# Two adjacency-attention layers on one core: x is turned by VectorE instead of TensorE, and five engine orders are rewritten

## The chip, the cores and the metric

The kernel runs on one core of a Trainium2 chip. A core has engines that each work through a list of instructions of their own: TensorE (PE; its weight loads are listed as PEld), VectorE (DVE), ScalarE (ACT), GpSimd (POOL) and SyncE (SP), which here issues the DMAs. They wait for one another by semaphores. The metric is the device time of one execution in microseconds (us), as the median of several runs; a shorter time is better.

## The reference

128 graphs of 128 nodes with 384 features go through two layers of attention with 12 heads of 32, each followed by a residual and a layer norm, all in float32:

```
# layer 0
q, k, v = x @ Wq.T, x @ Wk.T, x @ Wv.T + bv          # 12 heads of 32
scores = einsum(q, k) * 384 ** -0.5 + (adj + adj)
scores = where(any(scores != 0, -1), scores, -inf)    # rows of zeros are left out
x = layernorm(x + (softmax(scores) @ v) @ Wo.T + bo)
# layer 1
q, k, v = x @ Wq + bq, x @ Wk + bk, x @ Wv + bv
scores = einsum(q, k) / sqrt(32) + beta * adj
scores = where(adj > 0, scores, -9e15)
x = layernorm(x + softmax(scores) @ v)
```

## The kernel before

**Tiling.** The graphs are taken two at a time, 64 pairs. A step is a small function with a layer, a pair `q` and often a graph `g` of the pair: project_qk, project_v, scores, attend and so on. Projections are made with operands split in two parts: `hi` is the value rounded to fp32r, `lo` the rest, and split_product makes three matmuls (L407, L408, L409) for each of three chunks of 128 features. They need x turned, with features on the partitions.

**How x gets there.** load_x (SP, L238) loads a pair into `x_in`; transpose_x (PE, L383 to L392, the matmul is L390) turns one graph of it with three matmuls against the identity into a PSUM bank; high_xT (ACT, L725) rounds that to `xT_hi`, and low_xT (DVE, through low_part, L1146) subtracts to `xT_lo`. residual0 (POOL, L1464) adds the bias `bo` to `x_in` and writes `x_bo`, which add_residual0 (DVE) uses later.

**Layer 0.** After scores (PE, L458) negate (DVE, L1124) writes `neg_s` with the row maximum, exps (ACT, L806) makes the exponentials and row sums, fold_scores0 (POOL, L1487 and L1490) adds the scores up in `flip0`, abs_max and inverse_sums0 (DVE, L1173 to L1212) find rows of zeros and the factors, normalise0 (POOL, L1514, three instructions) applies them, flip_probs (DVE, L1140) turns the 32x32 blocks of the probabilities back into the buffer `flip0`, and spread_probs (SP, L291) moves them with four DMAs into `prob0T`, from which attend (PE, L474) multiplies by v. fold_scores0 of the next group waits for these DMAs (probT_loaded), since it writes the same buffer. Layer 1 has the same chain without fold and normalise, with a buffer of its own.

**PSUM.** Four banks hold scores, four are a ring for all other products; the table RING_USERS says in which order its users take the banks, and each waits for the last reader of its bank. scores waits before each of its first four matmuls for the reader of that one bank.

**The order of the work.** Nothing plans it at run time. Each engine has three lists written out by hand: first() for the fill, body(r, n) for a pair n together with other steps of pairs n-5 to n+2, and last() for the drain. Bodies 3 to 7 are written out, a loop of 27 turns runs two bodies each, 8 to 61, and last() ends pairs 62 and 63 and what is behind. In the bodies `m1` is the pair n-1, `p1` the pair n+1, and so on. An engine works in the order of its list and stands still at an unmet wait. Before the lists POOL makes `bq1s` (L1539) from a small DMA; DVE's low_weights (L1083) splits the first weights.

The lines that count for a step that is moved are these, in fold_scores0 and flip_probs:

```
pool.wait_ge(neg_done[0], q.count(H, g, H))
pool.wait_ge(probT_loaded[0], q.count(16 * NB, g, 0))
...
dve.wait_ge(probn_done, q.count(C, g, C))
dve.wait_ge(probT_loaded[layer], q.count(16 * NB, g, 0))
```

## Time and profile before

| | |
|---|---|
| median of 3 runs | 2112.15 us (2110.04 to 2113.02) |
| the profiled execution: time, span | 2112.39 us, 2110.6 us |
| mean granted clock of TensorE | 0.989 of full speed |
| busy share PE, PEld, DVE, ACT, POOL | 97, 91, 86, 89, 78% |
| DMA: mean rate, share of the 16 engines | 130 GB/s, 53.6% |
| pairs: fill until 109.45 us, 59 bodies until 1975.20, drain until 2110.60 | |

The span is the profiled stretch on the core; the execution's own time is 1.8 us longer. The end of the fill is taken as the first scores group of pair 3 on PE, and the end of the bodies as the end of the loop, so that 1865.75 us hold the 59 bodies. A matmul's duration in the trace runs from its start to its modelled end, which lies under the next ones; the distance from start to start is what it takes of PE. For a waiting engine the trace gives the idle time in brackets and the instruction or DMA that ended it.

### The profile page before, as it was taken

How to read it: one execution, taken by the hardware profiler on the slowest of the kernel's cores; microseconds unless marked ns; L12 is line 12 of the kernel's file. 1: busy time of each engine (PE TensorE's matmuls, PEld its weight loads, DVE VectorE, ACT ScalarE, POOL GpSimd, SP SyncE). 2: the span in 40 equal slices, each digit the busy share in tenths (PEclk: the TensorE clock that was granted, in tenths of full speed). 3: DMA queues.
4: the chain of work that ended last, by engine and by line, in shares of the span. 5: the costliest groups of instructions: out<-in, count | busy, mean ns of one | idle time of the engine just before them, and what ended most of it. 6: DMA issues, size and time to landing. Idle time of an engine off the chain costs nothing.

```text
span 2110.6 us, 86803 instructions
## 1 busy us (share of the span) xinstructions
PE 2045.8 (97%) x23808; PEld 1923.4 (91%) x23808; DVE 1815.6 (86%) x8324; ACT 1887.0 (89%) x7816; POOL 1641.5 (78%) x2187
## 2 busy tenths in 40 slices
PE   6899999999999999999999999999999999999985
PEld 5889999999999999999999999999999999999974
DVE  4588988988888988988988988988988888988885
ACT  4589999999999999999999999999999999999886
...
GB/s 140 76 101 129 143 132 125 139 132 130 135 134 129 137 131 131 139 130 129 140 130 130 139 132 127 141 131 127 140 133 125 140 133 127 137 133 128 128 128 106
DMA packets 225438, 274.19 MB, mean 130 GB/s; under 512 B 25680, under 2 KB 225360, under 8 KB 225360
## 3 DMA queue, kind: packets, MB, share of 16 engines
q1 hardware_dynamic: 225360, 273.26, 53.6%
...
## 4 chain that ended last, share of the span: by engine, by line
PE 88%; issue 3%; POOL 3%; DMA 2%; DVE 2%; SPq 1%; ACT 0%; POOLq 0%; DVEq 0%; ACTq 0%
PE r_bank L407 22%; PE r_bank L408 21%; PE r_bank L409 21%; PE s_bank L458 10%; PE r_bank L474 8%; PE r_bank L390 2%; DMA prob0T<-flip 2%; PE r_bank L400 2%; PE r_bank L486 2%; SPq L291 1%; POOL prob L1514 1%; DVE flip L1140 1%; POOL flip L1487 1%; DVE neg_s L1124 0%; DMA prob1T<-stage 0%
## 5 line engine op out<-in xcount | busy, mean ns | idle before, releaser
L806 ACT ACTIVATE prob<-neg_s,heads 128x128 f32<-128x128 f32 x3072 | 1192.1, 395 | 10.6 <-DVE heads L1124 9.2
L806 ACT ACTIVATION_READ_ACCUMULATOR prob<-neg_s,heads 128x1 f32 x3072 | 598.2, 195 | 0.0
L1514 POOL TENSOR_TENSOR prob<-prob,heads 128x512 f32<-128x512 f32 x384 | 389.8, 1043 | 101.4 <-DVE heads L1212 101.3
L407 PE MATMUL r_bank<-xT_hi,w_hi 128*128 128x256 f32 x1152 | 357.2, 310 | 7.7 <-DVE w_lo L1083 4.3
L1487 POOL TENSOR_TENSOR flip<-neg_s 128x768 f32<-128x768 f32 x128 | 235.8, 1842 | 163.5 <-DMA prob0T<-flip 163.5
L1124 DVE CUSTOM_DVE_ANT_0 neg_s<-s_bank,bias 128x128 f32<-128x128 f32 x1536 | 333.8, 286 | 23.1 <-PE s_bank L458 19.2
L1124 DVE CUSTOM_DVE_ANT_0 neg_s<-s_bank,adj 128x128 f32<-128x128 f32 x1536 | 334.0, 286 | 9.1 <-PE s_bank L458 7.0
L407 PE MATMUL r_bank<-x1T_hi,w_hi 128*128 128x256 f32 x1152 | 330.8, 287 | 2.1 <-DVE x1T_lo L1146 2.1
L408 PE MATMUL r_bank<-xT_lo,w_hi 128*128 128x256 f32 x1152 | 327.6, 284 | 0.0
L409 PE MATMUL r_bank<-xT_hi,w_lo 128*128 128x256 f32 x1152 | 327.3, 284 | 0.0
L408 PE MATMUL r_bank<-x1T_lo,w_hi 128*128 128x256 f32 x1152 | 324.9, 282 | 0.0
L409 PE MATMUL r_bank<-x1T_hi,w_lo 128*128 128x256 f32 x1152 | 324.8, 282 | 0.0
L1124 DVE DVE_READ_ACCUMULATOR2_ANT heads<- 128x1 f32 x3072 | 256.3, 83 | 0.0
L407 PEld LDWEIGHTS r_bank<-xT_hi,w_hi 128*128 128x128 f32 x1152 | 219.4, 190 | 36.1 <-ACT k1T L764 10.1
L1140 DVE STREAM_TRANSPOSE flip<-prob 128x1536 f32<-128x1536 f32 x128 | 227.4, 1776 | 20.0 <-POOL prob L1514 17.5
L1140 DVE STREAM_TRANSPOSE stage<-prob 128x1536 f32<-128x1536 f32 x128 | 225.4, 1761 | 4.3 <-DMA prob1T<-stage 4.3
L407 PEld LDWEIGHTS r_bank<-x1T_hi,w_hi 128*128 128x128 f32 x1152 | 217.8, 189 | 3.6 <-issue 3.4
L408 PEld LDWEIGHTS r_bank<-xT_lo,w_hi 128*128 128x128 f32 x1152 | 220.5, 191 | 0.0
L409 PEld LDWEIGHTS r_bank<-xT_hi,w_lo 128*128 128x128 f32 x1152 | 219.9, 191 | 0.0
L408 PEld LDWEIGHTS r_bank<-x1T_lo,w_hi 128*128 128x128 f32 x1152 | 218.0, 189 | 0.0
L409 PEld LDWEIGHTS r_bank<-x1T_hi,w_lo 128*128 128x128 f32 x1152 | 217.5, 189 | 0.0
L1448 POOL TENSOR_TENSOR norm<-norm,neg_half 128x1 f32<-128x1 f32 x256 | 143.7, 561 | 21.3
...
## 6 DMA issues: line engine op xcount, KB each, us to landing
prob0T<-flip SPq DMA_DIRECT2D x512, 192.0 KB, 3.6
prob1T<-stage SPq DMA_DIRECT2D x512, 192.0 KB, 3.6
x_in<-in_x_dram SPq DMA_DIRECT2D x128, 192.0 KB, 3.3
out_dram<-y SPq DMA_DIRECT2D x128, 192.0 KB, 2.4
adj<-in_adj_dram SPq DMA_DIRECT2D x256, 64.0 KB, 2.7
...
```

What stands on the lines that cost most here:

```text
L390: mm = pe.transpose(ring(f"xt{g}")[:, c * P:(c + 1) * P], x_in[q.parity][:, g, c * P:(c + 1) * P], ident[:])
L407: pe.matmul(dst, a_hi(c), b_hi(c), start=(c == 0), stop=False)
L408: pe.matmul(dst, a_hi(c), b_lo(c), start=False, stop=False)
L409: mm = pe.matmul(dst, a_lo(c), b_hi(c), start=False, stop=(c == C - 1))
L458: mm = pe.matmul(s_bank[j][:, c * N:(c + 1) * N], qT[layer][q.parity][rows, c, m], kT[layer][q.parity][rows, c, m], start=True, stop=True)
L474: mm = pe.matmul(ring(name)[HD * j:HD * (j + 1), c * N:(c + 1) * N], v[layer][q.parity][:, g, f], probT[layer][:, :, HC * c + j, :], start ...
L806: act.activation(prob[layer][:, h, :], neg_s[layer][:, h, :], ACT.Exp, bias=neg_max[layer][:, h:h + 1], scale=-1.0, accum_out=row_sum[laye ...
L1124: dve.tensor_tensor_reduce(neg_s[layer][:, h, :], s_bank[b][:, (h // HC) * N:(h // HC + 1) * N], (adj0, bias1)[layer][q.parity][:, g, :], ...
L1140: dve.transpose(flip[layer].rearrange("p (j h b) -> p h j b", j=NB, h=H), prob[layer][:].rearrange("p h (j a) -> p h j a", j=NB)).then_inc ...
L1448: pool.tensor_tensor(rstd[layer][g][:], var_eps[layer][g][:], neg_half[:], ALU.pow).then_inc(rstd_steps[layer], 1)
L1487: pool.tensor_tensor(fold_a, neg_s[0][:, :, 0:N // 2], neg_s[0][:, :, N // 2:N], ALU.add).then_inc(fold_steps, 1)
L1514: pool.tensor_tensor(prob[0][:, hs, :], prob[0][:, hs, :], inv_sum0[:, hs].unsqueeze(2).to_broadcast([P, HC, N]), ALU.mult).then_inc(probn ...
```

## The change

- transpose_x and its users of the PSUM ring are gone. load_q (SP) loads each pair with four DMAs into one buffer `x_q`, in runs of 96 elements; flip_x (DVE) turns the 32x32 blocks of one graph with one instruction into `xT` in SBUF; high_xT (ACT) and low_xT, which is now POOL's, read `xT` with a step of 32 elements. The features come in a permuted order, so the rows of layer 0's Wq, Wk and Wv are loaded in that order too, by four DMAs each; those of Wq and Wk are issued by ACT ahead of its other work.
- x is loaded a second time, straight into `x_bo`, and residual0 adds the bias in place.
- scores waits once a group, for the whole group before, and project_qk waits for the `lo` part only in its first of six products.
- The lists of all five engines are written in another order, in first(), body() and last().

The core of the diff:

```diff
-RING_USERS = ["g0_4", "v1_1", "v0_1", "x1t0", "g0_5", "x1t1", "xt0", "pv0_0",
-              "pv1_0", "xt1", "g1_0", "g1_1", "ot_0", "g0_0", "g1_2", "g1_3",
-              "g1_4", "wo_0", "pv1_1", "pv0_1", "g0_1", "g1_5", "g0_2", "g0_3",
-              "ot_1", "wo_1", "v0_0", "v1_0"]
+RING_USERS = ["v0_1", "g1_0", "v1_0", "g1_1", "wo_0", "g1_2", "g1_3", "pv1_1",
+              "ot_1", "g1_4", "g1_5", "pv0_1", "g0_0", "wo_1", "g0_1", "g0_2",
+              "v0_0", "g0_3", "x1t0", "v1_1", "g0_4", "pv1_0", "x1t1", "g0_5",
+              "ot_0", "pv0_0"]
 RING = 4
-assert len(RING_USERS) % RING == 0
 BANK = {name: i % RING for i, name in enumerate(RING_USERS)}
...
         def _(sp):
+            def load_q(q):
+                if q.valid():
+                    sp.wait_ge(xflip_done, q.count(1, 0, 0))
+                    for i in range(NB):
+                        sp.dma_start(x_q[HD * i:HD * (i + 1), :, :],
+                                     x[bass.ds(2 * q.index(), 2)].rearrange("g (j a) d -> a (g j) d", j=NB)[:, :, QD * i:QD * (i + 1)]
+                                     ).then_inc(xq_loaded, 16)
+
             def load_x(q):
                 if q.valid():
-                    b = q.parity
-
-                    sp.wait_ge(xt_done, q.plus(-2).count(1, 1, 1))
-                    sp.wait_ge(x_bo_done, q.plus(-2).count(1, 1, 1))
+                    sp.wait_ge(y0_done, q.plus(-2).count(1, 1, 1))
                     for g in range(2):
-                        sp.dma_start(x_in[b][:, g, :], x[bass.ds(2 * q.index() + g, 1)].rearrange("g (j a) d -> a j (g d)", j=NB)
-                                     ).then_inc(x_loaded[b], 16)
...
+            def load_rows(i):
+                for k in range(NB):
+                    sp.dma_start(w_stage[i][HD * k:HD * (k + 1), :, :],
+                                 wts[i][QD * k:QD * (k + 1), :].rearrange("(c b) o -> b c o", c=C)).then_inc(w_loaded[i], 16)
+
+
+            load_q(Pair(0, 0))
+            load_rows(WV0)
             for layer, b_ in enumerate((bv0, bv1)):
...
             def body(r, off):
                 n = Pair(r, off)
-                m5, m4, m3, m2, m1, p1, p2 = (n.plus(-5), n.plus(-4), n.plus(-3), n.plus(-2), n.plus(-1), n.plus(1), n.plus(2))
-
-                spread_probs(1, m4, 1)
-                load_adj0(p1)
+                m5, m4, m3, m1, p2 = (n.plus(-5), n.plus(-4), n.plus(-3), n.plus(-1), n.plus(2))
+
+                load_q(p2)
                 spread_probs(0, m1, 1)
-                load_adj1(m2)
                 store(m5, 1)
                 spread_probs(1, m3, 0)
+                load_adj0(p2)
+                store(m4, 0)
                 spread_probs(0, n, 0)
-                load_x(p2)
-                store(m4, 0)
+                load_adj1(m1)
+                load_x(n)
+                spread_probs(1, m3, 1)
...
-            def transpose_x(q, g, r):
-                if q.valid():
-                    pe.wait_ge(*last_read(read, BANK[f"xt{g}"], r))
-                    read[BANK[f"xt{g}"]] = (xt_lo_done, q.off, 1, g, 1)
-                    pe.wait_ge(x_loaded[q.parity], q.loads(2))
-                    for c in range(C):
-                        mm = pe.transpose(ring(f"xt{g}")[:, c * P:(c + 1) * P],
-                                          x_in[q.parity][:, g, c * P:(c + 1) * P], ident[:])
-                    mm.then_inc(xt_done, 1)
...
                     pe.wait_ge(*last_read(read, BANK[name], r))
                     read[BANK[name]] = (g_out[layer], q.off, 3, 0, j + 1)
 
-                    pe.wait_ge(lo_done[layer], q.count(1, 1, 1))
+                    if j == 0:
+                        pe.wait_ge(lo_done[layer], q.count(1, 1, 1))
...
                     m = slice(g * N, (g + 1) * N)
+                    pe.wait_ge(*last_read(s_read, 0, r))
+                    s_read[0] = (neg_done[layer], q.off, H, g, H)
                     for h in range(H):
                         c, j = divmod(h, HC)
-                        if c == 0:
-
-                            pe.wait_ge(*last_read(s_read, j, r))
-                            s_read[j] = (neg_done[layer], q.off, H, g, C * (j + 1))
...
-                m4, m3, m2, m1, p1, p2 = (n.plus(-4), n.plus(-3), n.plus(-2), n.plus(-1), n.plus(1), n.plus(2))
+                m4, m3, m2, m1, p1 = (n.plus(-4), n.plus(-3), n.plus(-2), n.plus(-1), n.plus(1))
 
                 scores(0, n, 0, r)
-                transpose_x(p1, 1, r)
+                project_v(0, n, 1, r)
                 project_qk(1, m2, 0, r)
+                project_v(1, m2, 0, r)
                 project_qk(1, m2, 1, r)
-                transpose_out1(m4, 0, r)
-                project_qk(0, p1, 0, r)
+                project_out0(m1, 0, r)
...
         @block.scalar
         def _(act):
+            def load_rows(i):
+                for k in range(NB):
+                    act.dma_start(w_stage[i][HD * k:HD * (k + 1), :, :],
+                                  wts[i][QD * k:QD * (k + 1), :].rearrange("(c b) o -> b c o", c=C)).then_inc(w_loaded[i], 16)
+
+            load_rows(WQ0)
+            load_rows(WK0)
+
             def high_weights(*which):
                 for i in which:
-                    act.wait_ge(w_loaded[i], 16)
+                    act.wait_ge(w_loaded[i], 16 * (NB if i in (WV0, WQ0, WK0) else 1))
                     act.activation(w_hi[i][:], w_stage[i], ACT.Copy).then_inc(w_hi_done[i], 1)
 
+            def rows_xT(g):
+                return xT[:, :, g * N:(g + 1) * N].rearrange("p c (j a) -> p c a j", j=NB)
+
             def high_xT(q, g):
                 if q.valid():
-                    act.wait_ge(xt_done, q.count(1, g, 1))
+                    act.wait_ge(xflip_done, q.count(1, g, 1))
                     if g == 0:
                         act.wait_ge(v_done[0], q.count(1, 0, 0))
                         act.wait_ge(g_done[0], q.count(3, 0, 0))
-                    act.activation(xT_hi[:, :, g * N:(g + 1) * N],
-                                   ring(f"xt{g}")[:, 0:D].rearrange("p (c n) -> p c n", c=C), ACT.Copy
-                                   ).then_inc(xt_hi_done, 1)
+                    act.activation(xT_hi[:, :, g * N:(g + 1) * N].rearrange("p c (a j) -> p c a j", j=NB), rows_xT(g), ACT.Copy).then_inc(xt_hi_done, 1)
...
 
-            def low_xT(q, g):
-                if q.valid():
-                    if g == 0:
-                        dve.wait_ge(v_done[0], q.count(1, 0, 0))
-                    m = slice(g * N, (g + 1) * N)
-                    low_part(xT_lo[:, :, m], f"xt{g}", xT_hi[:, :, m], xt_hi_done, xt_lo_done, q, g)
+            def flip_x(q, g):
+                if q.valid():
+                    dve.wait_ge(xq_loaded, q.count(8 * NB, 1, 8 * NB))
+                    dve.wait_ge(xt_lo_done, q.plus(-1).count(1, g, 1))
+                    dve.transpose(xT[:, :, g * N:(g + 1) * N].rearrange("p c (j a) -> p c j a", j=NB),
+                                  x_q[:, g * NB:(g + 1) * NB, :].rearrange("p j (c b) -> p c j b", c=C)
...
                         pool.wait_ge(small_loaded, 16 * 4)
                         pool.wait_ge(const_done, 1)
                     pool.wait_ge(x_loaded[b], q.loads(2))
-                    pool.wait_ge(y0_done, q.plus(-2).count(1, 1, 1))
                     for g in range(2):
-                        pool.tensor_tensor(x_bo[b][:, g, :], x_in[b][:, g, :], bo_row[:], ALU.add
+                        pool.tensor_tensor(x_bo[b][:, g, :], x_bo[b][:, g, :], bo_row[:], ALU.add
                                            ).then_inc(x_bo_done, 1)
...
+            def low_xT(q, g):
+                if q.valid():
+                    pool.wait_ge(xt_hi_done, q.count(1, g, 1))
+                    if g == 0:
+                        pool.wait_ge(v_done[0], q.count(1, 0, 0))
+                        pool.wait_ge(g_done[0], q.count(3, 0, 0))
+                    m = slice(g * N, (g + 1) * N)
+                    pool.tensor_tensor(*(t.rearrange("p c (a j) -> p c a j", j=NB) if i != 1 else t.rearrange("p c (j a) -> p c a j", j=NB)
+                                        for i, t in enumerate((xT_lo[:, :, m], xT[:, :, m], xT_hi[:, :, m].bitcast(F32)))), ALU.subtract
+                                      ).then_inc(xt_lo_done, 1)
...
-                m5, m4, m3, m2, m1 = (n.plus(-5), n.plus(-4), n.plus(-3), n.plus(-2), n.plus(-1))
-
-                late_x1(m3, 0)
-                make_bias1(m3, 1)
+                m4, m2, m1, p1 = (n.plus(-4), n.plus(-2), n.plus(-1), n.plus(1))
+
                 residual1(m4, 0)
-                inverse_std(1, m5, 1)
-                residual0(n, r)
+                normalise0(m1, 1)
+                residual0(m1, r)
+                make_bias1(m2, 0)
+                inverse_std(1, m4, 0)
+                low_xT(p1, 0)
+                low_xT(p1, 1)
                 fold_scores0(n, 0)
-                inverse_std(1, m4, 0)
+                inverse_std(0, m1, 0)
                 normalise0(n, 0)
-                late_x1(m3, 1)
-                make_bias1(m2, 0)
-                inverse_std(0, m1, 0)
+                late_x1(m2, 0)
+                residual1(m4, 1)
+                make_bias1(m2, 1)
                 inverse_std(0, m1, 1)
-                residual1(m4, 1)
+                inverse_std(1, m4, 1)
+                late_x1(m2, 1)
                 fold_scores0(n, 1)
-                normalise0(n, 1)
```

What moves on TensorE, at the end of a body and the start of the next (`prob0T` and `v_1`, `prob1T` and `v_0` are attend of the two layers, `k0T,q0T` scores of layer 0, `x1T_hi` a projection of layer 1; in brackets the semaphores that are waited for). Before:

```order
L390 MATMUL r_bank<-ident,x_in 128x128 [waits x_loaded_1,v_out_0]
L390 MATMUL r_bank<-ident,x_in 128x128 x2
L474 MATMUL r_bank<-prob0T,v_1 32x128 [waits probT_loaded_0,v_out_0,x1t_lo_done]
L474 MATMUL r_bank<-prob0T,v_1 32x128 x11
L474 MATMUL r_bank<-prob1T,v_0 32x128 [waits probT_loaded_1,v_out_1,g_out_0]
L474 MATMUL r_bank<-prob1T,v_0 32x128 x11
L458 MATMUL s_bank<-k0T,q0T 128x128 [waits neg_done_1,g_out_0]
L458 MATMUL s_bank<-k0T,q0T 128x128 [waits neg_done_1] x3
L458 MATMUL s_bank<-k0T,q0T 128x128 x8
L390 MATMUL r_bank<-ident,x_in 128x128 [waits x_loaded_1,x1t_lo_done]
L390 MATMUL r_bank<-ident,x_in 128x128 x2
L407 MATMUL r_bank<-x1T_hi,w_hi 128x256 [waits x1t_lo_done,xt_lo_done]
```

After:

```order
L489 MATMUL r_bank<-ident,o1T 128x128 [waits o1t_out,g_out_0]
L489 MATMUL r_bank<-ident,o1T 128x128 x2
L477 MATMUL r_bank<-prob0T,v_1 32x128 [waits probT_loaded_0,v_out_0,o1t_out]
L477 MATMUL r_bank<-prob0T,v_1 32x128 x11
L461 MATMUL s_bank<-k0T,q0T 128x128 [waits neg_done_1,g_out_0]
L461 MATMUL s_bank<-k0T,q0T 128x128 x11
L411 MATMUL r_bank<-w_hi,xT_hi 128x384 [waits xt_lo_done,y1_att_done]
L412 MATMUL r_bank<-w_lo,xT_hi 128x384
```

The two groups of L390 are gone; scores has one wait ahead of twelve matmuls where it had four waits; the product behind it is now project_v of the same pair's second graph, and attend of layer 1 stands elsewhere.

On POOL, in a body between normalise0 of a pair's second graph and the fold of the next pair (`norm_1` rows are inverse_std, `bias` rows make_bias1, L1464 and L1458 residual0, L1487 and L1492 the fold, L1506 residual1). Before, normalise0 stands at the end of the body before this, and then come:

```order
L1499 TENSOR_TENSOR x_late<-x_0,bv_row 128x384 [waits y1_done,x1_done]
L1475 TENSOR_SCALAR mask<-adj 128x128 [waits bias1_steps,adj1_loaded,neg_done_1]
L1477 TENSOR_SCALAR adj<-adj,beta_col 128x128
L1480 TENSOR_TENSOR bias_0<-adj,mask 128x128 [waits bias1_steps]
L1506 TENSOR_TENSOR y_0<-y_0,x_late 128x384 [waits late_done,y1_att_done]
L1445 TENSOR_SCALAR norm_1<-norm_1 128x1 [waits rstd_steps_1,norm_stats_1,x2_done]
L1448 TENSOR_TENSOR norm_1<-norm_1,neg_half 128x1 [waits rstd_steps_1]
L1452 TENSOR_SCALAR norm_1<-norm_1 128x1 [waits rstd_steps_1]
L1464 TENSOR_TENSOR x_bo<-x_in,bo_row 128x384 [waits y0_done,x_loaded_1]
L1464 TENSOR_TENSOR x_bo<-x_in,bo_row 128x384
L1487 TENSOR_TENSOR flip<-neg_s 128x768 [waits probT_loaded_0,neg_done_0]
L1490 TENSOR_TENSOR flip<-flip 128x384 [waits fold_steps]
```

After:

```order
L1519 TENSOR_TENSOR prob<-prob,heads 128x512 [waits inv0_steps]
L1519 TENSOR_TENSOR prob<-prob,heads 128x512 x2
L1458 TENSOR_TENSOR x_bo<-x_bo,bo_row 128x384 [waits x_loaded_1]
L1458 TENSOR_TENSOR x_bo<-x_bo,bo_row 128x384
L1469 TENSOR_SCALAR mask<-adj 128x128 [waits bias1_steps,adj1_loaded,neg_done_1]
L1471 TENSOR_SCALAR adj<-adj,beta_col 128x128
L1474 TENSOR_TENSOR bias_0<-adj,mask 128x128 [waits bias1_steps]
L1440 TENSOR_SCALAR norm_0<-norm_0 128x1 [waits rstd_steps_1,norm_stats_1,x2_done]
L1443 TENSOR_TENSOR norm_0<-norm_0,neg_half 128x1 [waits rstd_steps_1]
L1447 TENSOR_SCALAR norm_0<-norm_0 128x1 [waits rstd_steps_1]
L1483 TENSOR_TENSOR xT_lo<-xT,xT_hi 128x3x128 [waits g_done_0,v_done_0,xt_hi_done]
L1483 TENSOR_TENSOR xT_lo<-xT,xT_hi 128x3x128 [waits xt_hi_done]
```

The two low_xT (L1483) stand right ahead of the fold (L1492, the next row), with one make_bias1, one inverse_std and residual0 between them and normalise0 (L1519).

On POOL at the start, from bq1s to the first fold. Before:

```order
L1539 TENSOR_SCALAR bq1s<-bqk 128x3 [waits small_loaded]
L1464 TENSOR_TENSOR x_bo<-x_in,bo_row 128x384 [waits x_loaded_0,y0_done,const_done,small_loaded]
L1464 TENSOR_TENSOR x_bo<-x_in,bo_row 128x384
L1464 TENSOR_TENSOR x_bo<-x_in,bo_row 128x384 [waits y0_done,x_loaded_1]
L1464 TENSOR_TENSOR x_bo<-x_in,bo_row 128x384
L1487 TENSOR_TENSOR flip<-neg_s 128x768 [waits probT_loaded_0,neg_done_0]
```

After:

```order
L1546 TENSOR_SCALAR bq1s<-bqk 128x3 [waits small_loaded]
L1483 TENSOR_TENSOR xT_lo<-xT,xT_hi 128x3x128 [waits g_done_0,v_done_0,xt_hi_done]
L1483 TENSOR_TENSOR xT_lo<-xT,xT_hi 128x3x128 [waits xt_hi_done]
L1458 TENSOR_TENSOR x_bo<-x_bo,bo_row 128x384 [waits x_loaded_0,const_done,small_loaded]
L1458 TENSOR_TENSOR x_bo<-x_bo,bo_row 128x384
L1492 TENSOR_TENSOR flip<-neg_s 128x768 [waits probT_loaded_0,neg_done_0]
```

The low_xT of pair 0 now stand behind bq1s, and residual0 of the second pair is no longer ahead of the first fold.

## Rows read from the trace of the kernel before

**Rows 1.** The page: busy time of each engine, share of the span, instructions.

```profile
PE 2045.8 (97%) x23808; PEld 1923.4 (91%) x23808; DVE 1815.6 (86%) x8324; ACT 1887.0 (89%) x7816; POOL 1641.5 (78%) x2187
```

**Rows 2.** Windows: length; busy PE, PEld, DVE, ACT, POOL; PEclk, DMA share, GB/s.

```profile
395.98:1975.20 1579.22, 1579.22 (x18609) 1492.78 (x18605) 1415.05 (x6501) 1464.98 (x6100) 1275.32 (x1701) 1.00 0.55 133
...
109.45:1975.20 1865.75, 1862.62 (x21899) 1760.09 (x21903) 1665.61 (x7664) 1725.50 (x7192) 1499.69 (x1996) 1.00 0.55 132
1975.20:2110.60 135.40, 100.46 (x1195) 88.44 (x1186) 95.16 (x426) 101.75 (x414) 88.05 (x133) 0.91 0.49 119
```

**Rows 3.** Timeline of layer 0's chain: start, length, instruction [idle before, releaser].

```profile
1008.17 1.84 POOL L1487 TENSOR_TENSOR flip<-neg_s 128x768 f32<-128x768 f32 x1 [1.43 <-DMA prob0T<-flip]
...
1010.09 1.01 POOL L1490 TENSOR_TENSOR flip<-flip 128x384 f32<-128x384 f32 x1
...
1012.18 0.17 DVE L1212 SCALAR_TENSOR_TENSOR heads<-heads 128x12 f32<-128x12 f32 x1
...
1012.49 3.04 POOL L1514 TENSOR_TENSOR prob<-prob,heads 128x512 f32<-128x512 f32 x3
...
1015.65 1.78 DVE L1140 STREAM_TRANSPOSE flip<-prob 128x1536 f32<-128x1536 f32 x1 [0.28 <-POOL prob L1514]
...
1017.46 3.05 SPq L291 DMA_DIRECT2D prob0T<-flip  x4
...
1023.63 1.84 POOL L1487 TENSOR_TENSOR flip<-neg_s 128x768 f32<-128x768 f32 x1 [1.19 <-DMA prob0T<-flip]
```

**Rows 4.** Groups of 395.98 to 1975.20 (busy, mean ns, idle before): the fold.

```profile
L1487 POOL TENSOR_TENSOR flip<-neg_s 128x768 f32<-128x768 f32 x100 | 184.4, 1844 | 115.8 <-DMA prob0T<-flip 115.8
```

**Rows 5.** Timeline of TensorE: a scores group in mid-body, and the loop's head.

```profile
1011.28 0.95 PE L458 MATMUL s_bank<-k0T,q0T 32*128 32x128 f32 x24
1012.16 0.39 PE L407 MATMUL r_bank<-xT_hi,w_hi 128*128 128x256 f32 x1
...
1026.53 0.49 PE L390 MATMUL r_bank<-ident,x_in 128*128 128x128 f32 x3
1026.95 0.86 PE L474 MATMUL r_bank<-prob0T,v 128*32 128x128 f32 x24
...
1028.39 1.19 PE L458 MATMUL s_bank<-k0T,q0T 32*128 32x128 f32 x24
1029.52 0.55 PE L390 MATMUL r_bank<-ident,x_in 128*128 128x128 f32 x3
1029.82 0.36 PE L407 MATMUL r_bank<-x1T_hi,w_hi 128*128 128x256 f32 x1
```

**Rows 6.** Groups of 395.98 to 1975.20: what is replaced, and its nearest rows.

```profile
L1464 POOL TENSOR_TENSOR x_bo<-x_in,bo_row 128x384 f32<-128x384 f32 x100 | 99.4, 1015 | 0.0
...
L760 ACT ACTIVATE q0T<-r_bank 128x256 f32<-128x256 f32 x150 | 57.8, 386 | 4.6
L760 ACT ACTIVATE k0T<-r_bank 128x256 f32<-128x256 f32 x150 | 57.0, 380 | 32.3 <-PE r_bank L409 31.1
L1146 DVE TENSOR_TENSOR xT_lo<-r_bank,xT_hi 128x384 fp32r<-128x384 f32 x101 | 56.3, 558 | 26.7 <-ACT xT_hi L725 25.3
...
L725 ACT ACTIVATE xT_hi<-r_bank 128x384 fp32r<-128x384 f32 x100 | 48.9, 489 | 8.8 <-PE r_bank L390 7.0
```

**Rows 7.** Timeline of POOL: start of make_bias1 and end of inverse_std.

```profile
1016.59 0.66 POOL L1475 TENSOR_SCALAR mask<-adj 128x128 f32<-128x128 f32 x1
...
1019.80 0.27 POOL L1452 TENSOR_SCALAR norm<-norm 128x1 f32<-128x1 f32 x1 [0.21 <-POOL norm L1448]
```

**Rows 8.** Waits of SP's queue, 395.98 to 1975.20: total us, times, longest.

```profile
SPq L289 <- PE r_bank L474: 277.7, 50, 6.1
```

**Rows 9.** Timeline of the start: TensorE's first projection, POOL's first own work.

```profile
10.23 0.55 PE L407 MATMUL r_bank<-xT_hi,w_hi 128*128 128x256 f32 x1 [4.33 <-DVE w_lo L1083]
...
16.94 0.26 POOL L1539 TENSOR_SCALAR bq1s<-bqk 128x3 f32<-128x3 f32 x1 [15.28 <-DMA bqk<-in_L_gnn_bk_dram]
```

**Rows 10.** Line L1487 from 0 to 130 us: ns, first and last start.

```profile
L1487 POOL TENSOR_TENSOR flip<-neg_s x7: 1816/1829/1849, 25.1 to 121.8; 128x768 f32<-128x768 f32 x7
```

More of the change, by code:

```diff
@@ L1541, in first @@
             def first():
[L1542 removed]
+                q0, q1, q2, q3 = (Pair(0, k) for k in range(4))
+                low_xT(q0, 0)
+                low_xT(q0, 1)
                 residual0(q0, 0)
[L1544 removed]
                 fold_scores0(q0, 0)
                 normalise0(q0, 0)
+                low_xT(q1, 0)
+                low_xT(q1, 1)
                 fold_scores0(q0, 1)
                 normalise0(q0, 1)
[L1549 removed]
@@ L1577, in last @@
-                make_bias1(z3, 0)
-                make_bias1(z3, 1)
+                z0, z1, z2, z3, z4, z5 = (Pair(LOOP_N, PAIRS - 1 - k - LOOP_N) for k in range(6))
+                make_bias1(z3, 0)
+                normalise0(z2, 1)
+                residual1(z5, 0)
+                residual0(z2, LOOP_N)
+                low_xT(z0, 0)
+                low_xT(z0, 1)
+                make_bias1(z3, 1)
+                fold_scores0(z1, 0)
+                inverse_std(1, z5, 0)
+                normalise0(z1, 0)
```

796 lines of the change are left out of this document (389 added, 407 removed).

## Prediction

> **What bounds the kernel now.** I read the page first, for the busy time of each engine [rows 1]: TensorE (PE) is busy for 2045.8 of 2110.6 us, VectorE (DVE) and ScalarE (ACT) for 86 and 89%, GpSimd (POOL) for 78%. The average hides three stages, so the second view is the table of windows [rows 2]: after a fill that ends at 109.45 come 1865.75 us in which 59 bodies run (31.62 us for one pair of graphs), and a drain of 135.40. In the 25 turns of two pairs between 395.98 and 1975.20 PE is busy for the whole 1579.22 us at a granted clock of 1.00 (of the two levels the higher, 2.4 GHz), and ACT and DVE are idle for 114 and 164 of them. So the first bound is PE's own stream, 31.58 us a pair, and an instruction taken from it there saves its slot.
>
> The third view, the timeline, shows a second bound close behind. Layer 0's attention closes a ring: fold (L1487, L1490) on POOL, maximum and inverse (L1173 to L1212) on DVE, normalise (L1514) on POOL, flip (L1140) on DVE, four DMAs (L291) issued by SyncE (SP), and the next fold, which overwrites the buffer that the DMAs read [rows 3]. One round goes from 1008.17 to 1023.63 = 15.46 us. Leaving out the small gaps that other work makes in it, I estimate 15.4 at the least from these rows; two rounds make a pair, so the ring cannot go much under 30.8 us a pair. The fold waits for the DMA in every round, 115.8 us in 100 rounds [rows 4]: the ring is nearly tight already.
>
> **The change, part by part.**
>
> *Transposes leave PE.* Six matmuls of L390 a pair go, in two groups of three. By the starts in the timeline [rows 5] the first group holds PE from 1026.53 to 1026.95 = 0.42 us, the second from 1029.52 to 1029.82 = 0.30: 0.72 us a pair, and the work behind follows without a gap. PE then needs 31.62 − 0.72 = 30.90 us a pair. That is 0.1 above the ring's 30.8, and with two bounds so close a delay in either is not always absorbed. I take 0.65 of the 0.72, 59 × 0.65 = 38.4 us; the ends are 42.5 (PE alone decides) and 59 × 0.1 = 6 (the ring at 31.5).
>
> *VectorE turns x instead.* low_xT (L1146, 558 ns [rows 6]) leaves DVE and flip_x comes. Its 128x384 are a quarter of L1140's 128x1536, which takes 1.78 us [rows 3]: 0.44 us if it scales, and hardly above 0.56 with a fixed part. Two of each a pair: DVE gains or loses some 0.25 us, beside 164/50 = 3.3 us free a pair. Taken as nothing; were that gone, DVE would be late for the flip in the ring.
>
> *ACT reads SBUF.* high_xT (L725, 489 ns, from PSUM) now reads in steps of 32 elements. The nearest row with steps is k0T, which reads PSUM in steps of four elements and takes 380 ns, against 386 for q0T read in order [rows 6]. ACT is busy for 1464.98/50 = 29.3 us a pair, so under PE's 30.90 there are 1.6 left; even twice the time for both, +1.0, stays hidden. Nothing.
>
> *The subtraction goes to POOL.* Two low_xT a pair, reading xT in steps of 128 bytes, stand between normalise and the next fold. No POOL row reads in such steps. The nearest, TENSOR_TENSOR 128x384, takes 1015 ns [rows 6]; I take twice that, 2.03, as the upper end, and the row itself as the lower. POOL is busy for 1275.32/50 = 25.5 us a pair, 27.5 after, no bound by itself. In the ring it matters: from normalise at 1012.49 to the next fold at 1023.63 there are 11.14 us [rows 3], and POOL must put there normalise 3.04, residual0 2.03, make_bias1 with an inverse_std 3.48 (1016.59 to 1020.07 [rows 7]), and two low_xT of c each: 8.55 + 2c. That is free up to c = 1.3. At 1.015 it leaves 0.56 us. I take 1.015, since operation and size are the same.
>
> Here the Trainium skill speaks against the change. "GPSIMD Engine Reference", section "Performance pitfalls for Q7 kernels", says that a GpSimd kernel that reads SBUF at more than 8 bytes a step pays about 2.9 cycles an element instead of 1.9. By it low_xT would take some 1.5 us, an estimate from that page and the row of 1015 ns; no row here shows whether it holds for this operation.
>
> *One wait a scores group, fewer in project_qk.* A group of scores in mid-body takes 1011.28 to 1012.16 = 0.88 us with the same four waits that stand in the loop's first group, 1028.39 to 1029.52 = 1.13 [rows 5]. Since 0.88 is had with the waits, I give their removal nothing; were the 0.25 at the loop's head all theirs, it would be 27 × 0.25 = 6.8 us, which the range takes in. The one wait is for the twelfth head of the group before; the fourth of the old waits asked for that too, so nothing starts more than three matmuls later.
>
> *More DMAs on SP.* 24 a pair become 28: load_q's four. Four issues take 3.05 us [rows 3]; SP waits for PE alone for 277.7/50 = 5.6 us a pair [rows 8], which covers them. load_q stands right ahead of spread_probs(0, m1, 1), which is in the ring, and waits for flip_x, DVE's first work in the body; that spread waits for a normalise (3.04) and a flip (1.78) still to come. If flip_x were late, the spread would be as late. The second load of x, to x_bo, is issued half a body before residual0 wants it, against the 6.2 us from the first issue of four DMAs to their landing [rows 3]. Nothing.
>
> *Start.* PE's first projection starts at 10.23, behind w_lo; POOL's first own work is bq1s at 16.94, behind a small DMA [rows 9]. In the new order low_xT of pair 0 stands behind bq1s on POOL, and the first projection waits for it: 16.94 + 0.26 + 2 × 1.015 = 19.2, 9 us later. The first fold came at 25.1 with residual0 of pair 1 (2.03) ahead of it, which is moved away: 7 us later. Then the fill goes by the ring: seven folds from 25.1 to 121.8, 16.1 apart [rows 10]; at 15.4 six rounds give back 4. Fill and drain lie between 0 (the ring gives back all) and +12 (nothing back, the longer ends of the orders); I take +5.
>
> **Sum.** 2112.4 (the profiled execution's own time, 0.24 above the median of the runs) − 38.4 + 5 = **2079 us**, 31.0 a pair.
>
> **Rivals.** *A, the ring takes the bound.* low_xT costs some 1.5 on POOL, half as much again as the row of its size, or flips and DMAs of the ring queue behind new work. 2 × 1.5 − 2.59 = 0.4 us more in one of two rounds: 31.2 a pair, up to 31.5: 2112.4 − 59 × (0.4 … 0.1) + 5 = 2094 to 2111. For it: the fold's wait in every round. Against it: PE waits for nothing in the loop, so the ring of before fits in 31.58 with something to spare. By the skill's rule the time is this rival's lower end, 2094.
>
> *B, slower.* The subtraction on POOL costs 2.03, twice its plain row. The ring grows by 2 × 2.03 − 2.59 = 1.5 to 32.3 a pair, PE waits for probabilities and xT_lo, and the time is 2112.4 + 59 × 0.65 + 5 = 2156. It decides from c = 1.7, where 30.8 + 2c − 2.59 reaches 31.62. For it: no POOL row reads in such steps. Against it: the fold reads runs of 64 out of 128 elements and takes 1844/768 = 2.4 ns an element, no more than plain rows at 1015/384 = 2.6.
>
> *C, more is gained.* The whole 0.72, the loop head's 0.25 and a fill that is no later: 2112.4 − 42.5 − 6.8 = 2063; with a shorter drain (PE works 100.46 of its 135.40 us [rows 2]) some 10 less.
>
> *D, the time stays.* PE waits elsewhere for as long as the transposes took, because the five new orders meet less well: 2112 ± 4. PE's loop without waits speaks for the old orders; of the new ones no row speaks.
>
> **How the numbers follow.** Forecast 0.57 (2068 to 2090), A 0.20, C 0.10 (2053 to 2067), B 0.09 (2115 to 2156), D 0.04. The range takes in A whole and C nearly whole, 2054 to 2110; B and most of D are left out. What a measurement can tell from no change is 0.2%, 4.2 us. Faster by more: forecast, C and most of A, 0.83; the same: D's middle and A's tail, 0.05; slower: B and D's upper side, 0.12.
>
> **What would show it.** Right: no transpose of x on PE, PE busy for over 98% of the loop at 30.9 to 31.1 us a pair, low_xT on POOL at 1.0 to 1.1 us, a first projection at 19 to 20, and the fold's wait for its DMA under 1 us a round. Wrong: PE with waits on ACT or DVE in the loop (A or B, told apart by low_xT's duration), a fold with no wait ahead of it because POOL is late itself (B), or a fill longer than 125 us.

## The result, and the profile after

| | before | after |
|---|---|---|
| median of the runs | 2112.09 us (4 runs, 2110.04 to 2113.02) | 2125.39 us (4 runs, 2122.73 to 2127.11) |
| the profiled execution, its span | 2112.39, 2110.6 us | 2122.73, 2120.9 us |

The ratio is 1.0061 with an interval of 1.0049 to 1.0072: the changed kernel is 13 us slower, where 33 us faster had been forecast.

The page of the changed kernel, busy time by engine, to be read against [rows 1]:

```profile
PE 2023.5 (95%) x23424; PEld 1879.7 (89%) x23424; DVE 1811.5 (85%) x8324; ACT 1922.1 (91%) x7816; POOL 1788.5 (84%) x2315
```

TensorE has 384 matmuls fewer and 22 us less busy time, POOL 147 us more. Where the time stands shows when both traces are cut at the same work: the first scores group of pair 3 ends the fill, the first one of pair 61 ends 58 bodies. Windows of the kernel before, cut there (length; busy PE, PEld, DVE, ACT, POOL; PEclk, DMA share, GB/s):

```profile
0.00:109.45 109.45, 82.71 (x723) 74.90 (x723) 54.85 (x236) 59.74 (x211) 53.80 (x59) 0.92 0.39 106
109.45:1944.40 1834.95, 1831.82 (x21546) 1730.82 (x21546) 1637.97 (x7535) 1696.69 (x7071) 1474.82 (x1962) 1.00 0.55 132
1944.40:2110.60 166.20, 131.26 (x1543) 117.71 (x1539) 122.80 (x555) 130.57 (x535) 112.92 (x167) 0.92 0.51 122
```

And of the changed kernel:

```profile
0.00:113.59 113.59, 73.86 (x687) 67.73 (x687) 54.43 (x234) 60.81 (x205) 62.87 (x69) 0.95 0.46 113
113.59:1946.08 1832.49, 1816.35 (x21201) 1694.03 (x21202) 1634.03 (x7533) 1727.36 (x7069) 1608.47 (x2081) 1.00 0.59 145
1946.08:2120.90 174.82, 133.29 (x1540) 117.93 (x1536) 123.08 (x558) 133.96 (x544) 117.15 (x167) 0.90 0.50 122
```

The fill is 4.1 us longer, the end 8.6. The 58 bodies take 31.595 us a pair where they took 31.637: the 0.72 us that left TensorE bought nothing. The granted clock is 1.00 in both loops, so it is not the clock. What took TensorE's place stands in the chain of work that ended last, by engine (a name with a q is the engine's queue of instructions, and `issue` is time for which the profile shows no wait). Before the change:

```profile
PE 88%; issue 3%; POOL 3%; DMA 2%; DVE 2%; SPq 1%; ACT 0%; POOLq 0%; DVEq 0%; ACTq 0%
```

After it, by engine and by line:

```profile
POOL 61%; issue 24%; DMA 4%; POOLq 3%; DVE 3%; PE 2%; SPq 2%; ACT 1%; DVEq 0%; ACTq 0%
POOL prob L1519 12%; POOL flip L1492 11%; POOL norm L1443 6%; POOL y L1511 5%; POOL x_bo L1458 5%; POOL x_late L1504 5%; POOL adj L1471 4%; POOL xT_lo L1483 4%; POOL mask L1469 3%; DMA prob0T<-flip 3%; POOL norm L1440 2%; SPq L300 2%; POOL bias L1474 1%; DVE neg_s L1120 1%; POOL flip L1495 1%
```

That reads like a POOL that has too much to do. The timeline of two rounds of layer 0's ring says something else; first POOL (fold L1492, normalise L1519, low_xT L1483), to be read against [rows 3]:

```profile
1012.55 1.82 POOL L1492 TENSOR_TENSOR flip<-neg_s 128x768 f32<-128x768 f32 x1 [0.50 <-DMA prob0T<-flip]
...
1016.85 3.04 POOL L1519 TENSOR_TENSOR prob<-prob,heads 128x512 f32<-128x512 f32 x3
...
1028.20 1.82 POOL L1492 TENSOR_TENSOR flip<-neg_s 128x768 f32<-128x768 f32 x1 [0.25 <-DMA prob0T<-flip]
...
1032.61 3.04 POOL L1519 TENSOR_TENSOR prob<-prob,heads 128x512 f32<-128x512 f32 x3 [0.52 <-DVE heads L1209]
...
1041.13 2.39 POOL L1483 TENSOR_TENSOR xT_lo<-xT,xT_hi 128x384 fp32r<-128x384 f32 x2
1044.39 1.82 POOL L1492 TENSOR_TENSOR flip<-neg_s 128x768 f32<-128x768 f32 x1 [0.86 <-DMA prob0T<-flip]
```

Each of these folds waits for the DMAs, the one behind low_xT too: low_xT ends at 1043.52, and the fold starts 0.87 us later, once the last DMA has landed. Then VectorE's flips, and SP's queue, in the same stretch:

```profile
1020.01 1.78 DVE L1136 STREAM_TRANSPOSE flip<-prob 128x1536 f32<-128x1536 f32 x1
...
1035.90 1.77 DVE L1136 STREAM_TRANSPOSE flip<-prob 128x1536 f32<-128x1536 f32 x1
```

```profile
1019.80 1.33 SPq L252 DMA_DIRECT2D adj<-in_adj_dram  x2
1021.35 0.65 SPq L265 DMA_DIRECT2D out_dram<-y  x1
1022.16 2.99 SPq L300 DMA_DIRECT2D prob0T<-flip  x4
1025.41 1.47 SPq L259 DMA_DIRECT2D adj<-in_adj_dram  x2
...
1037.70 3.07 SPq L300 DMA_DIRECT2D prob0T<-flip  x4
1041.06 0.64 SPq L265 DMA_DIRECT2D out_dram<-y  x1
```

In the even round the flip ends at 1021.79 and its first DMA is issued at 1022.16, 0.37 us later, because SP has just got its adjacency load free (it waits for the same pair's negate of graph 1, line L1120) and puts two loads and a store ahead. Over the loop this wait is the longest of SP's queue, 6.1 us a pair (400 to 1946: us in total, times, longest):

```profile
SPq L252 <- DVE heads L1120: 296.8, 49, 6.5
```

In the odd round the first DMA follows the flip at once (1037.67, 1037.70), but from there to the next fold it takes 6.69 us against 6.04 in the even one. What follows the fourth DMA differs: a store of 192 KB behind the odd round, adjacency loads of 64 KB behind the even one. Averaged over the rounds 16 to 119 the two rounds take 15.68 and 15.94 us, 31.62 a pair, and every fold in them has a wait for the DMAs ahead of it: the ring alone accounts for the loop.

### The profile page after: what moved, and what is told of

Read it like the earlier page. It is cut to its first block, busy times and chain, and to the rows that moved or that the text cites. A ratio compares the mean times of both kernels' runs of the same rounds, so it can differ in the third digit from the quotient of the medians.

```text
span 2120.9 us, 85293 instructions
## 1 busy us (share of the span) xinstructions
PE 2023.5 (95%) x23424; PEld 1879.7 (89%) x23424; DVE 1811.5 (85%) x8324; ACT 1922.1 (91%) x7816; POOL 1788.5 (84%) x2315
## 4 chain that ended last, share of the span: by engine, by line
POOL 61%; issue 24%; DMA 4%; POOLq 3%; DVE 3%; PE 2%; SPq 2%; ACT 1%; DVEq 0%; ACTq 0%
POOL prob L1519 12%; POOL flip L1492 11%; POOL norm L1443 6%; POOL y L1511 5%; POOL x_bo L1458 5%; POOL x_late L1504 5%; POOL adj L1471 4%; POOL xT_lo L1483 4%; POOL mask L1469 3%; DMA prob0T<-flip 3%; POOL norm L1440 2%; SPq L300 2%; POOL bias L1474 1%; DVE neg_s L1120 1%; POOL flip L1495 1%
## 5 line engine op out<-in xcount | busy, mean ns | idle before, releaser
L1519 POOL TENSOR_TENSOR prob<-prob,heads 128x512 f32<-128x512 f32 x384 | 388.9, 1041 | 41.8 <-DVE heads L1209 41.8
L1120 DVE CUSTOM_DVE_ANT_0 neg_s<-s_bank,adj 128x128 f32<-128x128 f32 x1536 | 335.2, 286 | 50.5 <-issue 36.4
L411 PE MATMUL r_bank<-xT_hi,w_hi 128*128 128x256 f32 x1152 | 339.2, 294 | 32.4 <-POOL xT_lo L1483 29.0
L1120 DVE CUSTOM_DVE_ANT_0 neg_s<-s_bank,bias 128x128 f32<-128x128 f32 x1536 | 334.2, 286 | 15.7 <-issue 11.1
L1492 POOL TENSOR_TENSOR flip<-neg_s 128x768 f32<-128x768 f32 x128 | 233.6, 1825 | 80.0 <-DMA prob0T<-flip 71.4
L1120 DVE DVE_READ_ACCUMULATOR2_ANT heads<- 128x1 f32 x3072 | 255.5, 83 | 0.1
L1136 DVE STREAM_TRANSPOSE stage<-prob 128x1536 f32<-128x1536 f32 x128 | 226.0, 1766 | 10.9 <-DMA prob1T<-stage 10.3
```

Of the source, the lines that this page charges most:

```text
L411: pe.matmul(dst, a_hi(c), b_hi(c), start=(c == 0), stop=False)
L1120: dve.tensor_tensor_reduce(neg_s[layer][:, h, :], s_bank[b][:, (h // HC) * N:(h // HC + 1) * N], (adj0, bias1)[layer][q.parity][:, g, :], ...
L1136: dve.transpose(flip[layer].rearrange("p (j h b) -> p h j b", j=NB, h=H), prob[layer][:].rearrange("p h (j a) -> p h j a", j=NB)).then_inc ...
L1492: pool.tensor_tensor(fold_a, neg_s[0][:, :, 0:N // 2], neg_s[0][:, :, N // 2:N], ALU.add).then_inc(fold_steps, 1)
L1519: pool.tensor_tensor(prob[0][:, hs, :], prob[0][:, hs, :], inv_sum0[:, hs].unsqueeze(2).to_broadcast([P, HC, N]), ALU.mult).then_inc(probn ...
```

## The experiments

The theories: **ring** (layer 0's ring bounds the loop, and the new order of SP's list made it longer), **POOL** (its list, with low_xT in it, bounds the loop), **TensorE** (it still bounds it, and small waits eat the saving). Medians of the kernel before in the three sets of runs: 2113.49, 2112.51 and 2112.50 us.

**e1_adj_behind.**

```diff
 # SP, body()
-                load_adj0(p2)
-                store(m4, 0)
                 spread_probs(0, n, 0)
+                load_adj0(p2)
+                store(m4, 0)
```

> The changed kernel with one edit in SP's body: load_adj0(n+2) and store(n-4, 0) go behind spread_probs(0, n, 0) instead of ahead of it. Ring theory (layer 0's ring of fold, inverse, normalise, flip and DMAs bounds the loop; in it the first DMA of the even round is issued 0.39 us after the flip, because SP still issues the adjacency load and the store): 59 x 0.39 = 23 us less, about 2102, and the even round goes from 15.68 to 15.3. POOL theory (POOL's own list, longer by two low_xT, is the bound): no change, 2125. TensorE theory (TensorE still bounds the loop, its saving is eaten by small waits between its blocks): no change.

Measured: 2110.93 us (8 runs), 14.5 under the changed kernel; the ratio to the kernel before is 0.999 (0.9979 to 1.0001). SP's queue in it, where the flip ends 0.03 us ahead of the first row:

```profile
1017.25 3.06 SPq L300 DMA_DIRECT2D prob0T<-flip  x4
1020.57 1.33 SPq L252 DMA_DIRECT2D adj<-in_adj_dram  x2
```

The even round fell from 15.68 to 15.41, the odd one hardly (15.88). Two lines of SP's list, with nothing taken from POOL or TensorE, gave 14.5 us, where POOL and TensorE theory both expected none. It is less than the 23 expected, since the ring of this order keeps 31.3 us a pair.

**e2_fold_half**, **e3_late_half.**

```diff
 # e2: fold_scores0
+                    hs = slice(0, H if isinstance(q.r, int) else H // 2)
-                    pool.tensor_tensor(fold_a, neg_s[0][:, :, 0:N // 2], neg_s[0][:, :, N // 2:N], ALU.add
+                    pool.tensor_tensor(fold_a[:, hs, :], neg_s[0][:, hs, 0:N // 2], neg_s[0][:, hs, N // 2:N], ALU.add
 ...
 # e3: in late_x1 and residual1, whose operands are then cut to the columns [:, d]
+                    d = slice(0, D if isinstance(q.r, int) else D // 2)
 ...
```

> The changed kernel with the first fold on half of the heads in the 54 bodies of the loop (the other half of the sums is left as it was, so rows of zeros are not found there). It takes about 0.92 us from each of the two rounds of the ring and as much from POOL's list. Ring theory: the ring falls to 29.8 us a pair, TensorE's 30.9 takes over, 54 x 0.7 = 38 us less, about 2087. POOL theory: POOL's list is 1.84 us a pair shorter, so also about 2087. TensorE theory: no change, 2125.

> The changed kernel with late_x1 and residual1 on half of the columns in the loop (the other half of the last residual is left out). That takes four times 0.5 us a pair from POOL's list, none of it in the ring. POOL theory: 54 x 0.7 = 38 us less (TensorE takes over at 30.9), about 2087. Ring theory: hardly anything, 2118 to 2125. TensorE theory: no change.

Measured: 2096.75 us with half of the fold, 2119.31 with half of late_x1 and residual1. Both take as much from POOL's list (twice 0.81 us a pair, the fold falling from 1825 to 1014 ns, and four times 0.41, late_x1 and residual1 falling from 1016 to some 600); the one in the ring brings 28.6 us, the one beside it 6. So it is the ring, not POOL's sum of work. Some of POOL's work beside the ring does matter: the odd round is 15.77 in e3, and how it gets there was not followed up. And e2 stops at 31.17 us a pair ((1921.83 − 114.07)/58, the first scores of pairs 61 and 3), not at TensorE's forecast 30.90.

**e4_before_third_turn**, on the kernel before.

```diff
 # PE, transpose_x
-                    for c in range(C):
+                    for c in range(C) if isinstance(r, int) else (C - 1,):
```

> The kernel before, with one of the three matmuls of each transposition of x in the 54 bodies of the loop (two thirds of x are not turned). The prediction's step, TensorE's saving alone: 0.48 us a pair, 54 x 0.48 = 26 us less, about 2086. Ring theory in its strong form (the ring of before was at its end already, 15.47 + 16.12 = 31.59 us a pair): no change, 2110 to 2112; in between if the ring gives way by some tenths only.

Measured: 2095.08 us, 18 less (ratio 0.9913, 0.9884 to 0.9942). The kernel before did give time for matmuls taken away, 0.36 us a pair by the first scores of pairs 61 and 3 (110.38 and 1924.31: 31.28). That is less than the 0.48 expected, but nearly what TensorE's own rows give: with one matmul left, the two groups take 0.22 and 0.09 us from start to start in the mean, where they took 0.42 and 0.30, 0.41 less. So TensorE was its bound, as the first step of the prediction has it, and the ring's strong form, that it was at its end already, falls. The ring did give way, to 31.3 us, in the old order of SP's list.

**e5_adj_first.**

```diff
 # SP, body(), several calls to a line here
-                load_q(p2); spread_probs(0, m1, 1); store(m5, 1); spread_probs(1, m3, 0); load_adj0(p2)
-                store(m4, 0); spread_probs(0, n, 0); load_adj1(m1); load_x(n); spread_probs(1, m3, 1)
+                load_q(p2); spread_probs(0, m1, 1); load_adj0(p1); store(m5, 1); spread_probs(1, m3, 0)
+                spread_probs(0, n, 0); load_adj1(m1); store(m4, 0); load_x(n); spread_probs(1, m3, 1)
 # SP, first(): load_adj0(q4) goes; last(): load_adj0(z0) behind spread_probs(0, z2, 1)
```

> The changed kernel with SP's body ordered so that nothing stands between a flip and its four DMAs of layer 0, and that the small adjacency loads (64 KB each) are what is issued right behind the fourth of them, instead of a store of 192 KB: spread_probs(0, n-1, 1), load_adj0(n+1), store, spread_probs(1, n-3, 0), spread_probs(0, n, 0), load_adj1, store, load_x, spread_probs(1, n-3, 1). Ring theory, with a fourth DMA that lands later when a large one follows it: the even round 15.68 to 15.3, the odd one 15.94 to 15.5, a ring of 30.8; TensorE's own pace, which the run with half a fold put at 31.1, takes over: 59 x 0.5 = 30 us less than the changed kernel, about 2095 to 2098. If the landing of the odd round does not depend on what follows, the odd round stays at 15.9 and the time at that of e1_adj_behind, 2111.

Measured: 2096.32 us, 29 under the changed kernel, as ring theory had it. The odd round, with the small loads behind its fourth DMA, in SP's queue and on POOL:

```profile
1026.81 3.10 SPq L300 DMA_DIRECT2D prob0T<-flip  x4
1030.20 1.34 SPq L252 DMA_DIRECT2D adj<-in_adj_dram  x2
```

```profile
1032.88 1.83 POOL L1492 TENSOR_TENSOR flip<-neg_s 128x768 f32<-128x768 f32 x1
```

From the first issue to the fold 6.07 us, where it was 6.69, and the fold has no wait in front. Its idle time over the loop shows the same; the fold's group (busy, mean ns, idle before) in the changed kernel (400 to 1946), in e1 and in e5 (400 to 1900 both):

```profile
L1492 POOL TENSOR_TENSOR flip<-neg_s 128x768 f32<-128x768 f32 x98 | 178.9, 1825 | 42.7 <-DMA prob0T<-flip 42.6
```

```profile
L1492 POOL TENSOR_TENSOR flip<-neg_s 128x768 f32<-128x768 f32 x96 | 175.8, 1831 | 24.9 <-DMA prob0T<-flip 24.3
```

```profile
L1492 POOL TENSOR_TENSOR flip<-neg_s 128x768 f32<-128x768 f32 x96 | 176.2, 1836 | 5.2 <-DMA prob0T<-flip 3.8
```

The changed kernel also moves more bytes in the loop (145 GB/s, 132 before). That is not what holds the fold up: e5 moves the same bytes, and from its fourth issue to the fold it takes 4.19 us in the even and 4.12 in the odd rounds in the mean, where the kernel before took 4.21 and 4.06.

**e6_bq1s_behind.**

```diff
 # POOL
-            pool.wait_ge(small_loaded, 16 * 4)
-            pool.tensor_scalar(bq1s[:], bqk1[:, 0, :], SCALE1, None, ALU.mult).then_inc(const_done, 1)
...
                 low_xT(q0, 0)
                 low_xT(q0, 1)
+                pool.wait_ge(small_loaded, 16 * 4)
+                pool.tensor_scalar(bq1s[:], bqk1[:, 0, :], SCALE1, None, ALU.mult).then_inc(const_done, 1)
```

> The changed kernel with bq1s, and its wait for the small loads, behind the two low_xT of pair 0 on POOL. Start theory (low_xT waits in vain for a load that it does not need): the first projection moves from 20.2 to about 13, the first fold from 33.9 to about 27, and the whole ends 5 to 7 us earlier, 2119 to 2120. If the fill is set by something else (the weights, the ring's rounds), under 2 us.

Measured: 2120.09 us, 5.3 less. TensorE's first projection, in the changed kernel and in e6:

```profile
20.24 0.55 PE L411 MATMUL r_bank<-xT_hi,w_hi 128*128 128x256 f32 x1 [20.24 <-POOL xT_lo L1483]
```

```profile
13.73 0.55 PE L411 MATMUL r_bank<-xT_hi,w_hi 128*128 128x256 f32 x1 [13.73 <-POOL xT_lo L1483]
```

The first seven folds go with it, from 33.9 to 127.6 in the changed kernel and 26.9 to 121.0 in e6 (line L1492 up to 130 us):

```profile
L1492 POOL TENSOR_TENSOR flip<-neg_s x7: 1812/1821/1856, 33.9 to 127.6; 128x768 f32<-128x768 f32 x7
```

```profile
L1492 POOL TENSOR_TENSOR flip<-neg_s x7: 1812/1817/1844, 26.9 to 121.0; 128x768 f32<-128x768 f32 x7
```

**e7_four_waits.** The four waits of a scores group, at c == 0 of each bank, as in the kernel before.

> The changed kernel with the four waits of a scores group, one a bank, as in the kernel before. If the single wait neither costs nor saves: within 3 us of 2125. If the single wait holds the first three matmuls up by as much as TensorE now waits for L1120's heads: at most 5 us less. If the four waits were what made the loop's first group longer: 27 x 0.25 = 7 us more.

Measured: 2126.53 us (2 runs), 1.1 more: neither a cost nor a gain that can be told.

**e8_combo**, e5 and e6 together, and **e12_combo_fold_half**, e8 with e2's half fold.

> Both edits, of e5_adj_first and e6_bq1s_behind, in one kernel: their gains add up if both theories hold, since one lies in the bodies and one in the fill: 2095 - 6 = about 2090, 1% under the kernel before.

> e8_combo with the first fold on half of the heads in the loop, as in e2_fold_half (rows of zeros are not found in the other half). If TensorE bounds the loop of e8_combo, at 31.13 us a pair: within 3 us of 2090, whereas the same edit took 28 us from the changed kernel. If the ring still bounds it: up to 54 x 0.5 = 27 us less.

Measured: 2090.07 us for e8, ratio 0.9898 (0.9881 to 0.9914), 35 under the changed kernel; 2088.89 for e12. The same half fold that was worth 28.6 us in the changed kernel is worth 1 here: the ring is off the chain, and TensorE bounds e8's loop. Its page agrees, the chain by engine:

```profile
PE 83%; POOL 5%; DMA 3%; DVE 3%; issue 3%; SPq 2%; ACT 0%; POOLq 0%; DVEq 0%; ACTq 0%
```

and its windows, cut at the same scores groups as above:

```profile
0.00:107.54 107.54, 73.50 (x688) 67.47 (x688) 54.55 (x234) 60.91 (x205) 63.38 (x69) 0.95 0.48 118
107.54:1912.87 1805.33, 1801.30 (x21202) 1690.85 (x21202) 1623.28 (x7534) 1744.12 (x7072) 1607.16 (x2082) 1.00 0.61 147
1912.87:2086.50 173.63, 131.02 (x1540) 116.26 (x1536) 122.28 (x557) 133.78 (x542) 116.35 (x166) 0.90 0.51 124
```

1805.33/58 = 31.13 us a pair, and an end of 173.6 us, 7.4 longer than before the change.

**e9_combo_store**, **e10_combo_shift**, **e11_combo_both**, for that end.

```diff
 # e9: SP, last()
                 spread_probs(1, z1, 0)
+                store(z2, 0)
                 spread_probs(1, z1, 1)
-                store(z2, 0)
 ...
 # e10: SP, at the start of last(); sp_passed is a new semaphore
+                for _ in range(17):
+                    sp.sem_inc(sp_passed, 1)
```

> e8_combo with store(z2, 0) back ahead of spread_probs(1, z1, 1) in SP's drain, as in the kernel before. There the store was issued at 2052.75, behind eight DMAs of probabilities, and VectorE's attention_out1 waited 3.2 us for its landing with a flip queued behind it. If that wait is on the chain of the drain: 3 us less than e8_combo, 2087. If the drain is held elsewhere: no change, 2090.

> e8_combo with 17 semaphore increments, which nothing waits for, at the start of SP's drain. In every run of the new order SP stood still for 4.4 to 4.7 us between the third and the fourth DMA of spread_probs(1, z0, 0), with no wait there. If that gap belongs to a place in SP's instruction list (the list had to be fetched there), the 17 instructions move it to a stretch in which SP waits anyway: 4 to 5 us less than e8_combo, 2085 to 2086, and the four DMAs stand 0.6 us apart. If it belongs to this DMA or its data: no change, 2090.

> The edits of e9_combo_store and e10_combo_shift together on e8_combo. If both theories hold: 2081 to 2084, a drain at least as short as that of the kernel before. If one holds: 2085 to 2087.

Measured: 2089.23 (2 runs), 2088.17 (2 runs) and 2086.84 us (4 runs, ratio 0.9879, 0.9862 to 0.9895). SP's four DMAs of spread_probs(1, z0, 0) in e8 and in e10 (start, length of all four):

```profile
2058.97 6.56 SPq L300 DMA_DIRECT2D prob1T<-stage  x4
```

```profile
2063.22 3.05 SPq L300 DMA_DIRECT2D prob1T<-stage  x4
```

The pause belongs to a place in SP's list: with 17 instructions ahead it is gone from these four. That the list is fetched there is the likely reason, not a shown one. It brought 2 us rather than 4 to 5, and the store under 1: neither can be told from no gain by itself. Together they brought 3.2, and the four runs of e11 (2084.10 to 2088.13) lie below the four of e8 (2088.31 to 2093.85). That is short of the 2081 to 2084 expected if both theories hold. e11 is the best version that was run, 26 us under the kernel before.

## Why the prediction was wrong

- **What bounds the kernel before**: right. TensorE was its bound (e4), and the ring stood close behind.
- **More DMAs on SP. "Nothing."** This is the step that failed: the order of SP's issues was given no price, and it cost the ring some 0.7 us a pair. It priced load_q, which is what the change adds, and not what the change moves: load_adj0(n+2) with a wait of its own, and a store, ahead of spread_probs(0, n, 0), 0.37 us a pair; and a store right behind the odd round's fourth DMA, 0.34 us (the mean from the fourth issue to the fold was 4.46 us there and 4.12 in e5). The order of SP's list was on record; SP's idle time of a pair [rows 8] said nothing about an issue that must come at a given moment. On a ring of 30.8 the two make 31.5, and it went to 31.6 and took back all that TensorE could save: 58 × (31.60 − 31.13) = 27 us. e5, which undoes both, gave 29.
- **The ring's least time**, 30.8 us a pair by the estimate: not tested. The rounds came down to 15.4 and 15.7 in e5, 31.1 a pair, with TensorE already the bound. The one round read for it [rows 3] was the shorter kind. In the next, 1023.63 to 1039.41 = 15.78 us (16.12 for its kind in the mean), the old order too had an adjacency load ahead of the probabilities:

```profile
1031.10 1.77 DVE L1140 STREAM_TRANSPOSE flip<-prob 128x1536 f32<-128x1536 f32 x1
...
1031.97 1.31 SPq L246 DMA_DIRECT2D adj<-in_adj_dram  x2
1033.47 3.02 SPq L291 DMA_DIRECT2D prob0T<-flip  x4
```

  The flip ends at 1032.87 and its first DMA is issued 0.60 us later (0.54 in the mean), so the cost that the change ran into stood in the trace of the kernel before, in one round of two.
- **Rival A** named the mechanism (DMAs of the ring queue behind new work) and put it at 31.5 us a pair at most. Its price was too low by 0.1 us a pair, its fill and end by 8 us in all, and its chance of 0.20 too small beside a forecast that put TensorE only 0.1 us above the ring.
- **Transposes leave PE**, 0.72 us a pair, 0.65 taken: mis-sized. With the ring out of the way TensorE gained 31.64 − 31.13 = 0.51. The 0.42 and 0.30 us between starts [rows 5] were not all the transposition's: they belong to its place. The same three matmuls on o1T took 0.25 before, and in the changed kernel, in L390's old places ahead of attend and behind scores, they take 0.42 and 0.30. From the kernel before:

```profile
1014.41 0.49 PE L486 MATMUL r_bank<-ident,o1T 128*128 128x128 f32 x3
1014.66 0.42 PE L407 MATMUL r_bank<-w_hi,o0T_hi 128*128 128x384 f32 x1
...
1027.63 0.84 PE L474 MATMUL r_bank<-prob1T,v 128*32 128x128 f32 x24
```

  and from the changed kernel:

```profile
1028.12 0.49 PE L489 MATMUL r_bank<-ident,o1T 128*128 128x128 f32 x3
1028.54 0.86 PE L477 MATMUL r_bank<-prob0T,v 128*32 128x128 f32 x24
1029.33 0.95 PE L461 MATMUL s_bank<-k0T,q0T 32*128 32x128 f32 x24
...
1041.61 0.55 PE L489 MATMUL r_bank<-ident,o1T 128*128 128x128 f32 x3
1041.91 0.36 PE L411 MATMUL r_bank<-x1T_hi,w_hi 128*128 128x256 f32 x1
```

  An attend ahead of another attend took 0.68 (1026.95 [rows 5] to 1027.63); in the new order no attend follows another, and each takes 0.79. That is 0.23 us a pair on o1T and some 0.26 on attend (4 × 0.79 against 2 × 0.68 + 2 × 0.77) given back, so that by difference other blocks gained some 0.3. This is read from the rows; no edit was made that moves these steps alone.
- **The subtraction on POOL**: between the ends taken. low_xT takes 1216 ns where the plain row of its size takes 1015:

```profile
L1483 POOL TENSOR_TENSOR xT_lo<-xT,xT_hi 128x384 fp32r<-128x384 f32 x98 | 117.0, 1216 | 0.0
...
L726 ACT ACTIVATE xT_hi<-xT 128x384 fp32r<-128x384 f32 x98 | 91.8, 937 | 0.1
L1149 DVE STREAM_TRANSPOSE xT<-x_q 128x384 f32<-128x384 f32 x97 | 55.4, 571 | 0.0
```

  It stayed under the 1.3 that the step gave as free, and the fold behind it still waited 0.86 us for the DMA. Rival B, from 1.7 on, did not come. The rule of the Trainium skill's "GPSIMD Engine Reference", "Performance pitfalls for Q7 kernels", half as much again, is not borne out for this operation, one of whose two inputs has such steps: 20% more.
- **ACT reads SBUF**: 937 ns, where 489 had been read from PSUM: the upper end, "twice the time". It stayed hidden, with TensorE at 31.13 in e8 and ACT busy for 1744.12/58 = 30.1 of them; but the cover is down to 1.1 us. **flip_x**, 571 ns: at the upper end of its estimate, 0.44 to 0.56.
- **One wait a scores group**: nothing, right (e7).
- **Start**: 20.2 instead of 19.2 for the first projection, and the seventh fold 5.8 us late (127.6 against 121.8 [rows 10]); right in kind and size, and e6 shows the cause. **The end** was thought to lie in the same +5: it alone lost 8.6 us. SP's store and its pause may account for some 3 of these (e11 against e8). Nor is the rest shown to be all the new order's: e4, with the drain of the kernel before, has an end of 171.0 us, 4.8 longer than that kernel's:

```profile
1924.31:2095.30 170.99, 135.04 (x1539) 121.00 (x1535) 123.17 (x556) 130.49 (x535) 113.36 (x167) 0.90 0.49 119
```

  In the profiles of the changed kernel, e1, e2, e3, e5, e6, e8 and e12 the end ranges from 172.7 to 176.8 us. What makes it longer is open.
- **The signs of being right**: two came although the forecast failed, TensorE busy for over 98% of the loop (1816.35 of 1832.49 us, 99%) and a fold's wait under 1 us a round (42.6/98 = 0.43). Both also hold when the ring is the bound, so they could not tell the two apart; the pace of 30.9 to 31.1 us could.

The sum, with measured terms: fill +4.1, 58 bodies −2.5, end +8.6 = +10.3 us for the profiled execution.
